# One row ring for all stages of a two-layer transformer kernel, and loads across stage borders

**Profile.** One profiled execution on the slowest core, in us unless ns is written; L12 is line 12 of the kernel. 1 busy time (PEld: TensorE's weight loads), 2 busy tenths in 40 slices (PEclk: granted clock), 3 DMA queues, 4 the chain that ended last, 5 costly groups with the idle time before them and its releaser, 6 DMA issues. The chain is left out here.

```text
span 3200.1 us, 48339 instructions
## 1 busy us (share of the span) xinstructions
PE 2756.0 (86%) x18398; PEld 1540.4 (48%) x18398; DVE 1661.0 (52%) x2725; ACT 1520.5 (48%) x3644; POOL 1138.0 (36%) x918
## 2 busy tenths in 40 slices
PE   3999983799999969999999478888679999999998
PEld 2555541444444427777777345455234444444443
DVE  3788873544454525565565258887343333332331
ACT  2888883322222216666666258888333233322221
POOL 0445451244444445666666314344101111101111
PEclk8999997899999979999999789999789999999999
DMA  3101003111111019999999600110310000000000
GB/s 121 35 31 62 31 15 122 40 41 40 44 62 42 27 48 303 280 284 292 288 280 288 131 35 28 54 41 19 127 56 14 27 1 27 27 27 27 27 1 27
DMA packets 152277, 277.82 MB, mean 87 GB/s; under 512 B 19952, under 2 KB 28912, under 8 KB 152048
## 3 DMA queue, kind: packets, MB, share of 16 engines
q1 hardware_dynamic: 115184, 207.39, 18.5%
q0 software_dynamic: 36864, 67.34, 10.0%
HBM read 198.86 MB, written 75.89 MB: 86 GB/s over the span
## 5 line engine op out<-in xcount | busy, mean ns | idle before, releaser
L711 POOL TENSOR_TENSOR at_p<-at_s,at_rs 128x1024 f32<-128x1024 f32 x128 | 243.1, 1899 | 518.7 <-DVE at_rs L636 506.8
L1095 POOL DMA_INDIRECT ids<-sh_tk,sh_su x256 | 252.5, 986 | 389.5 <-PE sh_gu L55 161.4
L55 PE MATMUL sh_gu<-sh_zT,sh_wgu 128*128 128x512 f16 x1536 | 341.7, 381 | 19.7 <-DVE sh_a L1056 14.6
L55 PE MATMUL ex_gu<-ex_xT,ex_h 128*128 128x256 f16 x3072 | 347.9, 273 | 1.7 <-issue 0.8
L55 PEld LDWEIGHTS ex_gu<-ex_xT,ex_h 128*128 128x128 f16 x3072 | 301.3, 98 | 51.3 <-issue 1.5
L538 ACT ACTIVATE at_s<-at_s,at_mx 128x154 f32<-128x154 f32 x768 | 315.7, 422 | 0.2
L1329 POOL DMA_INDIRECT xp<-ex_oo,ex_to x128 | 238.0, 1859 | 178.7 <-ACT ex_oo L1266 131.9
L1846 POOL TENSOR_TENSOR fe_prodT<-fe_pp,fe_prodT 128x512 f16<-128x512 f32 x64 | 76.8, 1200 | 629.9 <-ACT fe_prodT L1614 629.9
L55 PEld LDWEIGHTS sh_gu<-sh_zT,sh_wgu 128*128 128x128 f16 x1536 | 148.6, 98 | 200.8 <-issue 29.0
L395 PE MATMUL at_g<-id,at_p 128*128 128x128 f32 x1280 | 208.9, 291 | 30.0 <-POOL at_p L712 27.8
L1274 DVE SCALAR_TENSOR_TENSOR ex_h<-ex_w,ex_h 128x1024 f16<-128x1024 f32 x128 | 151.1, 1222 | 156.6 <-ACT ex_h L1225 151.7
(11 more groups left out here) (276 smaller groups left out, 4809.2 us busy)
## 6 DMA issues: line engine op xcount, KB each, us to landing
ex_w<-L_ffn_expert_gate_up_w SPq DMA_DIRECT2D x64, 1024.0 KB
ex_w<-L_ffn_expert_down_w SPq DMA_DIRECT2D x64, 512.0 KB
x<-at_x SPq DMA_DIRECT2D x14, 1024.0 KB, 5.1
sh_x<-x SPq DMA_DIRECT2D x8, 1024.0 KB
zrows<-sh_zs SPq DMA_DIRECT2D x32, 256.0 KB, 2.0
xp<-sh_x SPq DMA_DIRECT2D x8, 1024.0 KB, 5.5
fe_x<-x SPq DMA_DIRECT2D x8, 1024.0 KB, 8.1
out<-fe_x SPq DMA_DIRECT2D x8, 1024.0 KB, 5.1
```

Of the source, the lines that this page charges most:

```text
L55: mm = nc.tensor.matmul(out, lhs(a, k), rhs(b, k), start=start and i == 0 and j == 0, stop=stop and i == n - 1 and j == 2)
L711: e.tensor_tensor(main, sb_[:, :, 0:P], rb[:, :, None].broadcast_to([P, HH, P]), ALU.mult)
L1095: e.indirect_dma_start(ids, bass.IndirectOffsetOnAxis(slotu[b % 2][:, t, j:j + 1], 0), pair[b % 2][:, t, j, :], None, bounds_check=SLOTS - ...
```

**Timings so far.**

| | us |
|---|---|
| time, median of three | 3188.33 |
| profiled execution, its own time | 3201.83 |
| its span | 3200.1 |
| PE busy | 2756.0 (86%) |
| DVE busy | 1661.0 (52%) |
| ACT busy | 1520.5 (48%) |
| POOL busy | 1138.0 (36%) |

**Task.**

```python
def reference(x, ctx_1024, mask, g_xattn, g_ffn, ...):
    # 16 heads of 32, 154 context rows, with mask, clip and biases
    x = x + tanh(g_xattn[0]) * cross_attention0(layernorm(x), ctx_1024, ctx_1024, mask, ...)
    # shared expert (silu(x@g) * (x@u)) @ down, sigmoid gate;
    # plus top 8 of 64 experts, capacity 256 rows each
    x = x + tanh(g_ffn[0]) * moe(layernorm(x), ...)
    # 16 heads of 32, no mask and no output projection
    x = x + tanh(g_xattn[1]) * cross_attention1(layernorm(x), ctx_1024, ctx_1024, ...)
    # 2 branches: (x V_k) * cumsum(y W_k), weighted by a softmax router, times U_k; then W_O
    x = x + tanh(g_ffn[1]) * fused_branches(layernorm(x), ...)
    return x
```

**Patch.** Five buffers of 1 MB (`ring`) are set aside once for the whole program, and each stage takes them in an order of its own: for row blocks, and for float32 weights on their way to be split. A small class for each stage (`Attention`, `Shared`, `Experts`, `Fused`) holds its semaphores and what can be loaded ahead; its `sync_ahead` is called by the stage before, in that stage's queue of loads, behind waits for the stores that free the buffers. The prologues and their barriers are gone: weight splits are placed between the first block's turns and, in the shared stage, in the first four steps of the first block. One barrier stands between stages; the semaphores of a stage are cleared within the next one or the one after, and the last stores of a stage are awaited there. The first block's row tiles are taken in pairs. The last clears of the program are left out.

```diff
-def stage_end(nc, s):
-
-    nc.all_engine_barrier()
+def sync_clear(nc, s):
+
     for sem in s.values():
         nc.sync.sem_clear(sem)
-    nc.all_engine_barrier()
...
+    def sync_ahead(self, before):        # Attention, the second one
+
+
+        e, lo1, lo2 = self.nc.sync, before.s["w1_lo"], before.s["w2_lo"]
+        self.sync_weights("wv")
+        e.wait_ge(lo1, 2 * (E - 2))
+        self.sync_weights("wk")
+        e.wait_ge(lo1, 2 * (E - 1))
+        self.sync_context(0, self.ctxb[0])
+        e.wait_ge(lo2, E - 1)
+        self.sync_context(1, self.ctxb[1])
+        e.wait_ge(lo1, 2 * E)
+        self.sync_weights("wq")
+        e.wait_ge(lo2, E)
+        e.wait_ge(*before.added)
+        self.sync_first()
...
-        def prologue():
...
-            nc.all_engine_barrier()
...
+                if not L0:
+                    at(-1, "keys", 0, 0)
+                    at(-1, "stats", 0, 0)
+                    at(-1, "keys", 1, 0)
+                else:
+                    at(-1, "stats", 0, 0)
+                    at(-1, "biases", 0, 0)
+                for t in range(0, TPB, 2):
+                    for what in ("prepare", "low", "turn"):
+                        at(-1, what, 0, t)
+                        at(-1, what, 0, t + 1)
+                    if t == 0:
+                        at(-1, "split", 0, 0)
+                if L0:
+                    at(-1, "keys", 0, 0)
+                    at(1, "split", 1, 0)
+                    at(3, "keys", 1, 0)
...
+                elif what == "biases":
+                    e.wait_ge(s["bias_in"], 64)
...
+                    if B == NB - 2:
+                        sync_ahead()
...
+    def sync_ahead(self, before):        # Shared
+
+        self.nc.sync.wait_ge(*before.stored(3))
+        sync_rows(self.nc, self.x[0], self.src, 0, self.s["x_in0"])
+        for i in range(3):
+            self.nc.sync.wait_ge(*before.stored(4 + i))
+            self.sync_piece(i)
...
+            split(0)                     # Shared, ScalarE; VectorE alike
             nrm.scalar_deviation(0)
-            for t in range(TPB):
+            for t in range(0, TPB, 2):
                 high(t)
+                high(t + 1)
                 turned(t)
+            split(1)
+            split(2)
             choose(0)
             for b in range(NB):
                 nxt = b + 1 < NB
                 for f in range(FB):
                     k = FB * b + f
+                    if b == 0 and f < 4:
+                        split(3 + f)
...
+    def sync_ahead(self, before, ids):   # Experts
+
+
+        for x in range(3):
+            self.nc.sync.wait_ge(*before.stored(3 + x))
+            self.sync_first(x)
+        self.nc.sync.wait_ge(*before.stored(6))
+        for x in range(2):
+            self.sync_second(x)
+        before.sync_scattered()
+        self.nc.sync.dma_start(self.rows[:, :, :], ids.rearrange("(r n) a -> r n a", r=P)).then_inc(self.s["ids_in"], 16)
...
+    def sync_ahead(self, before):        # Fused
+
+        for n in range(3):
+            self.nc.sync.wait_ge(*before.stored(3 + n))
+            self.sync_map(n)
+        self.nc.sync.wait_ge(*before.stored(6))
+        sync_rows(self.nc, self.x[0], self.src, 0, self.s["x_in0"])
...
+    with ExitStack() as ctx, ExitStack() as sh_sems:
+        ring = [ctx.enter_context(nc.sbuf_tensor(f"ring{i}", [P, TPB, D], F32)) for i in range(5)]
...
+        with ExitStack() as own:
+            A = Attention(nc, own, I, 0, ring, at_s, I["x"])
+
+            def sync_first():
+                A.sync_first()
+                A.sync_weights("wq", "wk")
+
+            constants(nc, K, I, sync_first)
+            attention(nc, K, A, x1, lambda: H.sync_ahead(A))
+        with ExitStack() as own:
+            X = Experts(nc, own, I, ring, ex_s)
+            shared_and_route(nc, K, H, A, xp, zrows, ids, lambda: X.sync_ahead(H, ids))
+            with ExitStack() as own1:
+                A = Attention(nc, own1, I, 1, ring, at_s, xp)
+                experts(nc, K, X, H, zrows, xp, ctx, lambda: A.sync_ahead(X))
+                sh_sems.close()
+                F = Fused(nc, I, ring, semaphores(nc, ctx, "fe", FE_SEMS), x3)
+                attention(nc, K, A, x3, lambda: F.sync_ahead(A))
+        fused_experts(nc, K, F, A, out)
```

**Effect.** Faster: a run takes 3.2% less time than it did.

The kernel takes 3089.99 us (median of four runs, 3083.24 to 3092.23) against 3190.37 us of the kernel before (four runs, 3184.82 to 3197.05). The ratio is 0.9681, with a 95% interval of 0.9656 to 0.9706: 100 us faster. The profiled execution took 3091.76 us, its span is 3090.0 us. The five buffers have the name `ring` for every stage now; TensorE's matmuls of a split product stand at L53.

The account below looks back on a forecast made before the run. Serial stretches at stage borders, with TensorE idle, were taken as the removable time, steady loops unchanged. Savings 18 + 36 + 12 + 22 + 13 + 2 = 103 us take 3188 to 3085 us, range 3060 to 3115.

Parts of the forecast that it names:

- Start: Program start to the first projection: near 40 us instead of 58.3, with rows and weights requested before the first barrier; 18 saved.
- Into the shared stage: First attention's last output to first gate matmul: 64.1 us become about 23, the first block gives back some 5; net 36.
- Into the experts: Shared stage to experts, 22.1 us before: weights are already there but the first gathers must follow; about 9 us saved.
- the thinner load queue in their loop: Expert stage, its DMA engines full: taking 4.5 MB of loads out of it saves perhaps 3 us.
- Into the second attention: End of the experts' scatters to first projection, 46.4 us: load, statistics, turns and a split stay, some 24; net 22.
- Into the last stage: Second attention to last stage: a barrier and three splits of 2.3 us remain, about 10 us; net 13 saved.
- the end: End of the program: the last clears give 2 us.
- The other side: Moved splits and early loads make first blocks lose what borders gain, near 3195 us; within 0.2% 0.02, slower 0.02.

**Why the prediction was right, and where a term was off.**

The forecast was 3085 us, the kernel takes 3089.99. The main cause of the 100 us is the one forecast: TensorE stood idle at each border between stages for a serial chain of store landing, barriers, cold loads, weight splits and the first block's statistics and turns, and the change takes links out of each such chain while the loops between them stay as they were. The traces show it: measured up to the next stage's first store (for the experts, to their first gate matmul and their last scatter), the borders with the start and the end give 97.4 us, and from the last attention output to the shared stage's first gate matmul alone 64.1 us became 19.9. TensorE's busy time did not fall (2756.0 and 2762.3 us). That the total came within 5 us is in part luck: several terms were off by 3 to 5 us, in both directions.

- **No single part of the change carries it.** With the loads requested at each stage's own start the kernel took 3138.85 us, with the wait for its own stores and two barriers with the clears at each end 3125.28 us, with the splits back in a prologue 3122.07 us: 49, 35 and 32 us lost, 116 together, more than the 100 gained. They are not shares of one sum: late loads also queue in an order that the kernel before did not have. What the pairing of the first block's row tiles is worth by itself no run shows.
- **Start, 18 us forecast: 17.4, by luck.** The forecast put the first projection near 40 us and counted no loss in the first block. The projection came 21.3 us earlier (58.26 to 36.95 us), and the first block gave 4 us back: two errors that cancelled. That the bias loads hold the first normalised tile was right: VectorE waited 7.27 us for them, until 18.05 us.
- **Into the shared stage, 36 forecast: 37.2.** Up to the first gate matmul the border gave 44.2 us and the first block, which carries four weight splits beside the routing, took 7.0 back (82.7 us from the first gate matmul to its store, 75.7 before). The forecast had 41 and 5, so here too two errors cancel in part.
- **Into the experts, 9 forecast: 7.7; from the thinner load queue in their loop, 3 forecast: nothing to be seen.** This step failed. The forecast took 4.5 MB of expert weights out of a stage whose DMA engines were full and expected time for it. First gate matmul to the end of the scatters took 608.1 us before and 609.2 after. The stage's traffic did not shrink: 164.4 MB moved in that stretch before and 166.4 MB after. The kernel before had requested the first three experts' weights before its first gate matmul as well, and the change puts 4.2 MB for the second attention (three weights at 1674 to 1702 us, and the context rows) into the end of this loop, which the forecast left out. With all loads requested at each stage's own start, so without those 4.2 MB, the stretch took 606.4 us; with other edits it took up to 617.1, so a difference of 3 us cannot be told from one trace.
- **Into the second attention, 22 forecast: 19.3.** The forecast left 24 us from the end of the scatters to the first projection; it took 29.0, where 46.4 stood before, and the first block gave back 1.8 of the miss. One wait was left out. VectorE stood in its queue at the copies of the first keys until 1750.77 us, though the rows were there: with the statistics ahead of the keys, in one run, they began 1.2 us after the barrier, not 6.8, and the projection came 3.3 us earlier after the scatters. The barrier itself opened 5.5 us after GpSimd's last instruction, but that is not a second error: the row load, which the forecast had counted, was requested at 1738.38 us and took 5.7 us, so it landed as the barrier opened at 1743.94. The remaining 2 us of the miss are open.
- **Into the last stage, 13 forecast: 13.5; the end, 2 forecast: 3.4.** What remained from the last store's issue to the last stage's first matmul was 10.4 us, against 10 forecast.
- **The other side, first blocks that lose what the borders gain, did not happen:** the first attention's gave back 4 us and the shared stage's 7.0. With the splits back in front, behind a barrier, these two stages reached their first store 9.0 and 14.3 us later, so the splits are mostly hidden now.

The Trainium skill, page "DMA: Bandwidth & Descriptors", section "Rules for kernel authors", says to issue a DMA early, compute, and wait on its semaphore late. The traces agree: the statistics of the shared stage begin 0.8 us after the last store's issue, and 4.4 to 18.0 us per border are lost when the same loads are issued late.

**What to carry to other kernels.**

Between two stages, write down the chain from the last store to the next stage's first matmul, and ask of each link whether it needs the other stage's end: here store landing, weight loads and most splits did not, and 97 us of 3190 went with them. Issue first what the first consumer needs: once the loads are no longer hidden, a small table behind 4 MB of weights came 10.2 us after its request, against 2.0 us when it was asked for first. An engine's own queue is a link too: statistics placed behind key copies began 5.5 us later after the barrier with nothing wrong but their place. And count what a stage takes over for the next one before expecting its loads to get fewer.

**What the runs showed of the hardware.**

- In the stages where GpSimd issues indirect DMAs, the closing barrier opens 5.5 to 5.8 us after GpSimd's last instruction, although GpSimd had waited for every transfer. At the end of the experts this was 5.5 us in the four kernels with one barrier (1738.47 to 1743.94 us in the changed one). At the end of the shared stage it was 5.7 to 5.8 us in the same four, while the time from the last store's issue to the first expert work varied between 1.5 and 2.7 us. At the end of the attentions, where GpSimd issues none, the next stage's work began 0.8 us after the last store's issue. What GpSimd does in that time no view here shows.
- The expert loop, with its DMA engines full, took between 606.4 and 617.1 us in the profiled executions of the six kernels, whose steady loop has the same work in all of them. Differences of 4 us do not show in one run of this kernel.
- In the one trace of the kernel before, the last block of the shared stage took 80.4 us; in the five traces of the changed kernel and its variants it took 67.5 us. Pauses that the profile puts down to nothing it shows held TensorE, and the granted clock fell behind them, from 1.00 to 0.50. About 10 of the 13 us are the pauses and 2.8 the matmuls after them. Their cause is open, and so is whether they belong to that execution or to the kernel.
